# Expert weights split three blocks ahead of their use, with VectorE's work and the closing parts reordered

### What does this kernel compute?

```python
# x: 8 x 128 tokens of 512
base = einsum('btd,od->bto', x, W)
logits = einsum('btd,ed->bte', x, Wr) + 5.0 * one_hot(language_ids, 8)
gates = softmax over the top 2 of logits, 0 elsewhere
y = base + 2.0 * einsum('bter,bte,eor->bto', einsum('btd,erd->bter', x, A), gates, B)

scores = sigmoid(y @ gate_w.T) + bias                 # 1024 x 16
cw = scores of the top 4, divided by their sum, 0 elsewhere
g = einsum('th,eih->eti', y, Wg)                       # inner width 256
u = einsum('th,eih->eti', y, Wu)
out = einsum('eti,ehi->th', silu(g) * u * cw.T[:, :, None], Wd)
out = out + silu(y @ Sg.T) * (y @ Su.T) @ Sd.T
return x + out
```

### Which lines change?

The SPLIT column now names, at a block, the entry that begins three blocks later; only where its place is not yet free (three entries of one block each) is it named one block later. The last rows of the routing and the order of VectorE's work between the shared tiles are changed: weigh and the halves of blocks_of_slots move, a third piece range of entry 1 moves behind the next tile's product, and VectorE's three register loads are made ahead of the first low_x. On ScalarE, VectorE and GpSimd each group is preceded by a copy of the closing part, with constant block numbers, instead of one closing part at the end with computed ones; GpSimd so needs no copied columns of row numbers. On the DMA queue's side, a load is issued before the landing of the load before it is announced.

```diff
 def later(n, place, turn):
-    with sp.If(n < entries):
-        sp.wait_ge(w_split, n - (RAWS - 1))
-        sp.sem_inc(sp_tick, 1)
-        load(n, place)
-        announce(place, turn)
+    with sp.If(n < entries + 1):
+        with sp.If(n < entries):
+            sp.wait_ge(w_split, n - (RAWS - 1))
+            sp.sem_inc(sp_tick, 1)
+            load(n, place)
+        announce((place - 1) % RAWS, turn - (place == 0))
...
+def close(g):                                  # ScalarE; VectorE and GpSimd alike
+    if g < GROUPS:
+        with act.If(half > 0):
+            block_steps(g * UNROLL + HEAD, g + SHARED_TURNS, HALF_GROUP)
+            finish(g * UNROLL + (HEAD + HALF_GROUP - 1), HALF_GROUP - 1, g + (SHARED_TURNS + 1))
+    with act.If(half < 1):
+        finish(g * UNROLL + (HEAD - 1), UNROLL - 1, g + SHARED_TURNS)
 def groups_from(g):
+    if g > 0:
+        with act.If(groups < g + 1):
+            close(g)
     if g < GROUPS:
         with act.If(groups > g):
             block_steps(g * UNROLL + HEAD, g + SHARED_TURNS, UNROLL)
             groups_from(g + 1)
 groups_from(0)
-with act.If(half < 1):
-    finish(groups * UNROLL + (HEAD - 1), UNROLL - 1, groups + SHARED_TURNS)
-with act.If(half > 0):
-    block_steps(groups.with_bounds(max_val=GROUPS - 1) * UNROLL + HEAD, ...)
-    finish(...)
...
-    stt(junk[:, 1], blocks_begin[:], const("lane_before"), live_nth[:], ALU.is_equal, ALU.mult, accum_out=first_of[:])
+    for k, later in enumerate(("lane", "lane_2", "lane_3")):
+        stt(junk[:, 5 + k], blocks_begin[:], const(later), live_nth[:], ALU.is_equal, ALU.mult, accum_out=begins[:, k:k + 1])
...
-    link(ts(after[:, 0:1], first_of[:], float(AHEAD), None, ALU.add))
+    now, in_2, in_3 = (begins[:, k:k + 1] for k in range(3))
+    link(stt(due[:, 0:1], now, 2.0, in_2, ALU.add, ALU.is_equal))
     nc.vector.tensor_copy(place_i[:], tab[:, ENTRY:ENTRY + 1])
-    link(stt(after[:, 1:2], after[:, 0:1], last_entry, after[:, 0:1], ALU.is_le, ALU.mult))
+    stt(due[:, 1:2], tab[:, ENTRY:ENTRY + 1], 2.5, in_3, ALU.add, ALU.is_gt)
+    link(tt(due[:, 2:3], due[:, 0:1], in_2, ALU.mult))
     ts(place_i[:], place_i[:], PLACES - 1, None, ALU.bitwise_and)
-    link(stt(tab[:, SPLIT:SPLIT + 1], first_of[:], 0.5, after[:, 1:2], ALU.is_gt, ALU.mult))
+    link(stt(due[:, 3:4], in_3, due[:, 1:2], due[:, 2:3], ALU.mult, ALU.max))
+    link(stt(tab[:, SPLIT:SPLIT + 1], due[:, 3:4], AHEAD + 1.5, due[:, 3:4], ALU.is_gt, ALU.mult))
...
 after_z = {1: [order_choices], 3: [count_groups, rows_of_tables],
-           4: [lambda: blocks_of_slots(0), lambda: blocks_of_slots(1)],
+           4: [weigh, lambda: blocks_of_slots(0)],
            5: ...}
-after_product = {..., 3: [assign_slots, part_slots, weigh],
-                 4: [lambda: lanes(0, 0, CHOICES // 4)],
+after_product = {..., 3: [assign_slots, part_slots],
+                 4: [lambda: blocks_of_slots(1), lambda: lanes(0, 0, CHOICES // 4)],
                  5: ...}
 for t in range(TILES):
     if t >= 1:
         low_z(t - 1, (t - 1) % 2)
     if t == TILES - 1:
+        of_step = None, None, dve.value_load(expert_at(0), min_val=0, max_val=E - 1)
+        groups = dve.value_load(group_count[0:1, 0:1], min_val=1, max_val=GROUPS)
+        half = dve.value_load(half_count[0:1, 0:1], min_val=0, max_val=1)
         low_x(0, 0)
...
     if t == TILES - 3:
         fixed(1, 0, HALF)
         decode()
-        fixed(1, HALF, THIRD)
     if t == TILES - 2:
-        fixed(1, THIRD, PIECES)
+        fixed(1, HALF, PIECES)
...
-def add_last_rows(b, buf, nth):                # GpSimd: columns copied by column_of_last, computed b
+def close(g):                                  # GpSimd
+    end = HEAD + g * UNROLL
+    for b in range(end - 2, end):
+        add_rows(b)
+    if g < GROUPS:
+        with pool.If(half > 0):
+            for b in range(end, end + HALF_GROUP):
+                add_rows(b)
```

More of the change, by code:

```diff
@@ L59 @@
                   ("choice", TOPK * E), ("iota_c", CE),
-                  ("lane", 1), ("lane_before", 1)):
+                  ("lane", 1), ("lane_2", 1), ("lane_3", 1)):
     CONST_COLS[_name] = (_at, _at + _n)
@@ L86, in constants @@
     put("lane", lane[:, None])
-    put("lane_before", lane[:, None] - 1)
+    put("lane_2", lane[:, None] + 2)
+    put("lane_3", lane[:, None] + 3)
     return c
@@ L186, in build @@
         live_nth = sb("live_nth", [P, E])
-        junk = sb("junk", [P, 5, E])
-        first_of = sb("first_of", [P, 1])
-        after = sb("after", [P, 2])
+        junk = sb("junk", [P, 8, E])
+        begins = sb("begins", [P, 3])
+        due = sb("due", [P, 4])
         ENTRY, OFFSET, EXPERT, SPLIT, ROW, BEGIN = range(6)
@@ L202, in build @@
         row_i = sb("row_i", [P, COLS], I32)
-        add_col = [sb(f"add_col{i}", [P, 1], I32) for i in range(4)]
         pipe = nc.sbuf_base + (-nc.sbuf_base) % 32
@@ L294, in build @@
         rows_landed = [sem(f"rows_landed{i}") for i in range(OUTS)]
-        add_col_ready = sem("add_col_ready")
         pool_tick = sem("pool_tick")
@@ L366, in _ @@
             load(RAWS + 1, 1)
-            for n in range(RAWS, TOPK + 1):
-                announce(n % RAWS, n // RAWS)
+            announce(0, 1)
             def later(n, place, turn):
-                with sp.If(n < entries):
-                    sp.wait_ge(w_split, n - (RAWS - 1))
-                    sp.sem_inc(sp_tick, 1)
-                    load(n, place)
-                    announce(place, turn)
-            FIRST, LAST = -(-(TOPK + 1) // RAWS), ENTRIES // RAWS
+                with sp.If(n < entries + 1):
[4 more added lines that the diff above has]
+                    announce((place - 1) % RAWS, turn - (place == 0))
+            FIRST, LAST = -(-(TOPK + 1) // RAWS), (ENTRIES + 1) // RAWS
             for n in range(TOPK + 1, FIRST * RAWS):
@@ L382, in _ @@
                     later(turn * RAWS + place, place, turn)
-            for n in range(LAST * RAWS, ENTRIES):
+            for n in range(LAST * RAWS, ENTRIES + 1):
                 later(n, n % RAWS, n // RAWS)
@@ L577, in _ @@
             groups_from(0)
-            with act.If(half < 1):
-                finish(groups * UNROLL + (HEAD - 1), UNROLL - 1, groups + SHARED_TURNS)
-            with act.If(half > 0):
-                block_steps(groups.with_bounds(max_val=GROUPS - 1) * UNROLL + HEAD, groups + SHARED_TURNS, HALF_GROUP)
-                finish(groups * UNROLL + (HEAD + HALF_GROUP - 1), HALF_GROUP - 1, groups + (SHARED_TURNS + 1))
         @block.vector
@@ L822, in _, with split_at, expert_at @@
             after_z = {1: [order_choices], 3: [count_groups, rows_of_tables],
-                       4: [lambda: blocks_of_slots(0), lambda: blocks_of_slots(1)],
+                       4: [weigh, lambda: blocks_of_slots(0)],
                        5: [lambda: lanes(0, CHOICES // 4, CHOICES // 2), lambda: lanes(1, 0, CHOICES // 4)]}
             after_product = {0: [lambda: rank_experts(TILES // 2 - 1), choose], 1: [assign_blocks],
-                             2: [count_entries, tabulate], 3: [assign_slots, part_slots, weigh],
-                             4: [lambda: lanes(0, 0, CHOICES // 4)],
+                             2: [count_entries, tabulate], 3: [assign_slots, part_slots],
+                             4: [lambda: blocks_of_slots(1), lambda: lanes(0, 0, CHOICES // 4)],
                              5: [lambda: lanes(1, CHOICES // 4, CHOICES // 2)]}
+            def split_at(b):
+                return table[0:1, SPLIT, bass.ds(b, 1)]
+            def expert_at(b):
+                return table[0:1, EXPERT, bass.ds(b, 1)]
             for t in range(TILES):
@@ L847, in _ @@
                     fixed(2, 2 * THIRD - PIECES, PIECES)
[L849 to L853, removed]
             def step(b, u, begun, beginning, expert, carry=False):
@@ L876, in step @@
                 return following
-            of_step = None, None, dve.value_load(expert_at(0), min_val=0, max_val=E - 1)
-            groups = dve.value_load(group_count[0:1, 0:1], min_val=1, max_val=GROUPS)
-            half = dve.value_load(half_count[0:1, 0:1], min_val=0, max_val=1)
             for b in range(HEAD):
@@ L887, in block_steps @@
                     of_step = step(first + u, u, *of_step, carry=(u == blocks - 1))
+            def close(g):
+                if g < GROUPS:
+                    with dve.If(half > 0):
+                        block_steps(g * UNROLL + HEAD, HALF_GROUP)
+                        low_z(g * UNROLL + (TILES + HEAD + HALF_GROUP - 1), (HEAD - 1) % 2)
+                with dve.If(half < 1):
+                    low_z(g * UNROLL + (TILES + HEAD - 1), (HEAD - 1) % 2)
             def groups_from(g):
+                if g > 0:
+                    with dve.If(groups < g + 1):
+                        close(g)
                 if g < GROUPS:
@@ L895, in _ @@
             groups_from(0)
-            with dve.If(half > 0):
```

(16 more changed lines are left out.)

### What did one profiled run look like?

How to read it: one execution, slowest core, us unless ns; L and a number is a source line. 1 busy time by engine, 2 the same in 40 slices (tenths; PEclk the granted TensorE clock), 3 DMA queues, 4 the chain that set the end, 5 groups by cost and what they waited for, 6 DMA issues and landing times.

```text
span 293.6 us, 6041 instructions
## 1 busy us (share of the span) xinstructions
PE 275.6 (94%) x1422; PEld 221.5 (75%) x1423; DVE 158.9 (54%) x322; ACT 145.0 (49%) x298; POOL 110.0 (37%) x94
## 2 busy tenths in 40 slices
PE   6999999999999999999999999899999999999950
PEld 2977887777677788888888888678888788787730
DVE  0893653988996777536435534853647433232310
ACT  2716624323486777537446636844847343433320
POOL 0000000002217254753745554465464555554430
PEclk9999999999999999999999999999999999999996
DMA  7995111005998999999995896596566666657252
GB/s 231 410 368 214 71 38 72 37 2 71 259 384 260 281 295 230 275 289 284 232 287 114 162 279 115 110 301 123 89 130 91 129 109 117 105 109 113 38 71 36
DMA packets 17494, 50.88 MB, mean 173 GB/s; under 512 B 3536, under 2 KB 3536, under 8 KB 17424
## 3 DMA queue, kind: packets, MB, share of 16 engines
q0 software_dynamic: 9744, 22.61, 41.4%
q1 hardware_dynamic: 7136, 25.81, 24.1%
q10 hardware_dynamic: 576, 2.10, 1.9%
HBM read 35.75 MB, written 16.85 MB: 179 GB/s over the span
## 4 chain that ended last, share of the span: by engine, by line
PE 75%; DVE 10%; ACT 4%; issue 3%; DMA 3%; DVEq 1%; POOLq 1%; SPq 0%; ACTq 0%
PE bank L929 22%; PE bank L931 21%; PE bank L930 21%; PE bank L1017 5%; DMA wcond<-cond_w 3%; PE bank L994 3%; DVE w_lo L642 2%; PE bank L955 1%; DVE z_lo L793 1%; ACT w_hi L431 1%; POOLq L93 1%; DVE acond L789 0%; DVE wc_lo L604 0%; ACT L454 0%; ACT o_sb L468 0%
## 5 line engine op out<-in xcount | busy, mean ns | idle before, releaser
L1202 POOL DMA_INDIRECT out_rows<-o_sb,row_i x34 | 55.0, 1618 | 37.6 <-issue 24.6
L929 PE MATMUL bank<-w_hi,x_hi 128*128 (+1 forms) x152 | 63.2, 416 | 0.3 <-issue 0.3
L931 PE MATMUL bank<-w_hi,x_lo 128*128 (+1 forms) x152 | 59.5, 391 | 0.0
L930 PE MATMUL bank<-w_lo,x_hi 128*128 (+1 forms) x152 | 59.4, 391 | 0.0
L1185 POOL DMA_INDIRECT xg<-y_rows,row_i x39 | 40.7, 1044 | 45.1 <-DVE acond L808 36.4
L642 DVE TENSOR_TENSOR w_lo<-raw,w_hi (+1 forms) x72 | 45.5, 685 | 9.7 <-ACT w_hi L431 9.1
L454 ACT ACTIVATE bcond<-bank 128x256 f32<-128x256 f32 x46 | 17.7, 384 | 53.0 <-PE bank L931 53.0
L468 ACT COPY o_sb<-bank 128x512 f32<-128x512 f32 x46 | 26.8, 583 | 33.6 <-PE bank L931 33.6
L793 DVE TENSOR_TENSOR z_lo<-bank,z_hi 128x256 fp32r<-128x256 f32 x46 | 19.3, 421 | 40.5 <-ACT z_hi L458 38.9
L431 ACT CAST w_hi<-raw (+1 forms) x72 | 39.6, 619 | 2.9 <-issue 2.5
L929 PE MATMUL bank<-w_hi,z_hi 128*128 (+1 forms) x92 | 37.3, 405 | 3.8 <-DVE z_lo L793 3.8
(11 more groups left out here) (158 smaller groups left out, 378.6 us busy)
## 6 DMA issues: line engine op xcount, KB each, us to landing
raw<-weights SPq DMA_DIRECT2D x24, 768.0 KB, 7.2
y_rows<-y_sb SPq DMA_DIRECT2D x8, 256.0 KB, 2.0
out_rows<-o_sb POOLq DMA_DIRECT2D x8, 256.0 KB, 7.5
xT<-x_t ACTq DMA_DIRECT2D x3, 512.0 KB, 8.0
xg<-y_rows,row_i POOLq DMA_INDIRECT x39, 4.2
out_rows<-o_sb,row_i POOLq DMA_INDIRECT x34, 5.0
xT<-x_t SPq DMA_DIRECT2D x1, 512.0 KB, 7.4
wcond<-cond_w SPq DMA_DIRECT2D x1, 512.0 KB, 9.5
```

The lines of the kernel that those rows point to most:

```text
L929: mm(acc, hi(c), wh(c), start=(c == 0), stop=False)
L930: mm(acc, hi(c), wl(c), start=False, stop=False)
L931: last = mm(acc, lo(c), wh(c), start=False, stop=(c == of - 1))
L1202: pool.indirect_dma_start(out=out, out_offset=bass.IndirectOffsetOnAxis(ap=row_i[:, b:b + 1], axis=0), in_=o_sb[:, b % OUTS], in_offset=No ...
```

### How long did it take before?

| what | before |
|---|---|
| median of three runs | 295.54 us |
| profiled execution, its own time | 295.37 us |
| span in the profile | 293.6 us |
| granted TensorE clock, mean | 0.991 of full |
| TensorE busy | 275.6 us (94%) |
| VectorE busy | 158.9 us (54%) |
| ScalarE busy | 145.0 us (49%) |
| GpSimd busy | 110.0 us (37%) |
| TensorE busy from 100 to 130 us | 30.0 of 30.0 us |
| TensorE busy from 280 to 293.6 us | 3.0 of 13.6 us |

### What happened to the run time?

Slower: a run takes 1.1% more time than it did.

The changed kernel takes 299.25 us (median of nine runs, 297.06 to 300.37), the kernel before 295.55 us beside it: a ratio of 1.0112, with a 95% interval of 1.0078 to 1.0146. It is slower by 3.3 us (by the ratio) to 3.7 us (by the medians), about 3.5 us, where 2.4 us of gain were forecast. Its profiled execution took 300.06 us, with a span of 298.2 us and a mean granted clock of 0.993; that one is near the slow end of its nine runs.

A forecast was written before the change was run, and what follows sets the result against it. The prediction took the kernel as bound by TensorE where the change acts and summed gains of 1.2 + 0.7 + 0.3 + 0.2 = 2.4 us off 295.54, giving 293.1 us, with 291.2 to 295.6 holding it 8 times in 10.

The forecast's parts named there:

- TensorE's busy time, 275.6 us: Whole kernel: TensorE taken as busy 275.6 of 293.6 us, so the gain must come from its six waits for z_lo, 3.8 us.
- loads that begin late: Weight loads begun only after later splits arrive late for two or three short entries; part of some 6 us added.
- The shared stage: Three z_lo waits there (0.64, 0.56, 0.61 us) are aimed at; part of 1.8 us comes back, leaving 1.2 us gain.
- The closing part: Jump to the closing part: 3.72 us of issue end in a z_lo wait up to 1.0 us; 0.7 us gained.
- The final scatter: End of the kernel: the scatter after the last o_sb may begin 0.3 us sooner without a computed column.
- The later splits: Splits matter only where they queue in front of z_hi and z_lo: at most 0.3 us, 0.2 in the sum.
- The strongest rival: Jumps at eight group borders plus late loads add some 6 us, ending near 299 us; slower by over 0.5% had 0.10.

### Why was the prediction wrong?

**The main cause of the loss was in no term of the sum: an address.** The prediction reckoned a gain of 2.4 us, 293.1 us, and the kernel took 299.25 us. The change enlarges and drops a few small buffers, and the buffers behind them, x_hi, x_lo, z_hi and z_lo among them, moved by 64 bytes, off a multiple of 128. Each large matmul that loads one of them then starts 233 ns after the one before it, not 228, though the granted clock is 1.00 in both, and TensorE is busy 94% of the span. With 64 unused bytes ahead of these buffers and nothing else changed, the kernel before took 298.25 us instead of 295.89 us (ratio 1.006, 1.0026 to 1.0094). With one scratch row put elsewhere, so that the addresses are the old ones, the changed kernel's ratio to before fell from 1.0112 to 1.0029, some 2.5 us. The step that failed is that the prediction took TensorE's busy time, 275.6 us, as fixed and looked for all change in its waits. It has no term for the pace of the matmuls, and gives no reason for that. The instructions of TensorE's large matmuls are indeed the same, but the time it is busy went to 280.3 us. The Trainium skill, "SBUF — State Buffer", section "Operand start alignment", states that an fp32 operand may start at any multiple of 4 bytes, and that this is about legality, not speed. The kernel runs with both addresses, which agrees with it, and one of them is slower by 5 ns a matmul.

**The second cause, weight loads that are issued early, was judged the wrong way round.** The prediction feared loads that begin late, for two or three short entries. What happened is the opposite: as a load no longer waits for the landing of the one before, four entries were asked for between 94 and 115 us where there had been three, and the queues moved 364 GB/s from 105 to 115 us instead of 274. Two gathers of rows then took 8.70 and 9.23 us to land instead of 6.82 and 4.93, the second was also issued 4.8 us later, behind a scatter that waited for a late landing, and TensorE waited for them, 1.16 and 1.11 us. With the old order of loads alone the kernel took 298.17 us, ratio 1.0071, with these two waits gone; with old loads and old addresses together 295.44 us against 295.46 us, so the two causes account for the whole loss. The loads' share, about 1 us, is the less certain: the interval of the ratio without it overlaps the one with it, both with the new addresses (1.0047 to 1.0095 against 1.0078 to 1.0146) and with the old ones (0.9978 to 1.0015 against 0.9997 to 1.0061).

**The shared stage, reckoned at 1.2 us, gave about 0.15 us.** Removing the three waits for z_lo (0.64, 0.56, 0.61 us) worked: none of them is in the trace after. But VectorE is busy for 18.0 of the 19 us from 72 to 91 us, and what is moved out of one wait's way stands in another's. With the loads' order and the addresses both put back, TensorE waits 0.32 us for the table (with the old split rule the wait is absent, so it is the extra operations of the new one), 0.35 us for lane_hot, and 0.96 us for the first gather, which is issued 0.4 us later and takes 0.5 us longer to land: 1.63 us of new waits against 1.81 us removed. The prediction named this return and put it at 0.6 us. TensorE's first shared matmul stood 0.15 us later than before, and its first down product of the blocks' stage, at 103.4 us, level with before.

**The closing part, reckoned at 0.7 us, gave about 0.5 us, and its reading was wrong.** The prediction put the wait of TensorE behind the jump at up to 1.0 us. That wait, at 273.87 us, is 0.37 us, with 0.32 us of issue ahead of it at 269.82; the one of 0.98 us stands at 190.51 us and has to do with two entries split in a row. With loads and addresses put back, TensorE stood 1.05 us behind the kernel before at 268 us, ahead of the closing half group, and 0.53 us behind at its last down product. **The final scatter**, reckoned at 0.3 us, gave 0.5 us: the gap behind the last o_sb fell from 0.80 to 0.27 us.

**The later splits, 0.2 us of gain in the sum, cost time in the trace.** The wait of 0.98 us that the kernel before has at 190.5 us, where two entries are split in adjacent blocks and their pieces stand in a row, stands at 171.6 us with the same 0.98 us. With loads and addresses put back, TensorE goes from 0.14 us ahead of the kernel before at 151 us to 0.52 us behind at 200 us, and to 1.88 us behind at 210 us, after the wait for a gather at 204 us (0.72 us). In the four traces with the new rule that gather lands 0 to 0.3 us before TensorE begins on its rows, in the four with the old rule 4.1 to 5.1 us. What the rule costs in the time of the kernel is open: the old rule was not run with loads and addresses put back, and alone in the changed kernel it gave 299.10 us, no gain, with a wait for another gather at 132 us (1.47 us).

**The strongest rival, 299 us from jumps at the group borders and late loads, named the right size for the wrong reason.** The group borders do jump (VectorE has 2.96 us of issue at 159.59 us in the changed kernel), but TensorE has no wait of its own there in that trace, and the kernel with all its closing parts kept, and loads and addresses put back, loses nothing. That its time came near the measured one is luck. In that kernel's trace the gains (0.15 us in the shared stage, 0.5 us in the closing part, 0.5 us at the final scatter) and 0.8 us that come back between 210 and 268 us, which were not taken apart, stand against the 2.0 us lost from 151 to 210 us.

Not explained: in one trace of each, the five kernels with 64 bytes more ahead of z reach the shared stage 0.5 to 0.9 us later than the kernel before, the two others 0.1 to 0.2 us later, though z isn't used up to there. Most of the difference between the two sets is there at 11 us already, in the first matmuls (acond by xT). These start 227 ns apart at first and 116 ns apart later, and the faster pace, with the granted clock at full (2.4 GHz) from then on, begins at 9.9 us in the two kernels and at 10.5 to 11.0 us in the five. (In the kernel before the granted clock is full from 4.9 us on, but it then waits 0.82 us for gh at 22 us, as none of the others does.) So up to 0.7 us of the 4.6 us by which the spans of the two traces differ come from there; no run shows whether that belongs to the address or to the execution.

### What carries over to other kernels?

Before a small gain or loss is put down to a change's logic, compare the addresses of the buffers that TensorE loads and the distance from matmul to matmul in a stretch without waits; if that distance differs, pad one side until the addresses agree, and measure again. In a kernel that is 94% TensorE, fix the loaded operands at the addresses that measured faster (here multiples of 128 bytes), with the pad in the allocation, so that a new scratch buffer can't move them. And before a transfer is issued earlier, ask what it will now overlap with: here it was gathers that TensorE waits for. Last, read the wait itself in the timeline, at its own place: the longest of a group of six waits was taken for the one behind the jump, which was 0.37 us.

### What did the runs show of the hardware?

- An fp32r matmul of 128 x 128 by 512 columns started 228 ns after the one before it when its loaded operand began at a multiple of 128 bytes, and 233 ns when it began 64 bytes past one (means over a trace); the address decides by operand (x 229 and z 233 ns in the same program). A multiple of 128 is not all there is to it: the matmuls that load y in the shared tiles, at a multiple of 128 in every kernel here, start 230 to 232 ns apart in all of them. Other offsets were not tried, nor was the streamed operand moved in the blocks, and why the matmuls come later is open: the rows of the loads into TensorE last 187 to 189 ns in both kernels.
- The cost is in no wait and in no share: TensorE is 94% busy in both kernels, as a slower matmul counts as busy.
- With weight loads issued ahead (364 GB/s instead of 274 from 105 to 115 us), the two gathers that TensorE met took 8.70 and 9.23 us to land instead of 6.82 and 4.93, the last of the shared adds 8.70 us instead of 4.17, and a scatter's wait for a landing went from 1.97 to 7.33 us.
- The runs of the changed kernel spread over 3.3 us, and with old loads and addresses over 1.4 us (294.91 to 296.31). But the kernel before spread over 1.5, 4.1 and 2.3 us in 9, 28 and 23 runs, so it isn't shown that the bunched loads make the time vary.
